# One FFN adapter packed into both halves of TensorE's array, its bias as an f16 product

**Trace summary.** How to read it: one execution, slowest core, us unless ns; L and a number is a source line. 1 busy time by engine, 2 the same in 40 slices (tenths; PEclk the granted TensorE clock), 3 DMA queues, 4 the chain that set the end, 5 groups by cost and what they waited for, 6 DMA issues and landing times.

```text
span 2145.8 us, 59260 instructions
## 1 busy us (share of the span) xinstructions
PE 1982.6 (92%) x25257; PEld 1283.6 (60%) x25257; DVE 1447.1 (67%) x3315; ACT 879.0 (41%) x1531; POOL 692.9 (32%) x902
## 2 busy tenths in 40 slices
PE   4889999999999999999999999999999999999966
PEld 2655747566574755657566574756657575565734
DVE  4668576776757667675776857677675766757563
ACT  3335344343434444344343534434343443434332
POOL 4253152432325232242522315233232523224030
PEclk9999999999999999999999999999999999999989
DMA  6213151231514223151331415223151422315020
GB/s 158 52 52 79 31 131 40 84 72 23 132 32 119 52 73 68 31 139 32 94 67 46 104 31 128 43 81 70 21 139 32 113 57 70 71 31 119 12 60 20
DMA packets 232989, 150.74 MB, mean 70 GB/s; under 512 B 153051, under 2 KB 203748, under 8 KB 232709
## 3 DMA queue, kind: packets, MB, share of 16 engines
q1 hardware_dynamic: 232726, 146.95, 28.8%
HBM read 36.98 MB, written 16.78 MB: 25 GB/s over the span
## 4 chain that ended last, share of the span: by engine, by line
PE 54%; DVE 15%; POOL 13%; SPq 6%; issue 6%; ACT 3%; DMA 2%; DVEq 1%; POOLq 0%; ACTq 0%
PE NS L1032 12%; PE ringF L1240 11%; PE ringA L1199 5%; SPq L433 4%; POOL QS L564 3%; DVE stats L1427 3%; PE ringF L1273 3%; PE ringF L1225 3%; POOL yout L564 3%; PE ringA L1099 3%; PE KV L1113 2%; DVE stage L1685 2%; POOL rstd L528 2%; PE ringA L1075 2%; PE ringF L926 2%
## 5 line engine op out<-in xcount | busy, mean ns | idle before, releaser
L1240 PE MATMUL ringF<-x,H 128*128 128x256 f16 x1536 | 237.9, 273 | 0.0
L1611 DVE TENSOR_REDUCE mx<-ringA 128x8 f32<-128x512 f32 x256 | 174.5, 682 | 62.7 <-PE ringA L1075 62.4
L714 ACT ACTIVATE E<-ringA,score_scale 128x512 f32<-128x512 f32 x256 | 174.3, 687 | 99.7 <-PE ringA L1099 99.6
L1240 PE MATMUL ringF<-H 128*128 128x128 f16 x1024 | 204.4, 220 | 1.4 <-DVE H L1696 1.4
L1662 DVE SCALAR_TENSOR_TENSOR X<-X,NS 128x320 f32<-128x320 f32 x160 | 78.1, 488 | 178.9 <-PE NS L1032 173.7
L926 PE MATMUL ringA<-xT,wqkv 128*128 128x512 f16 x768 | 176.5, 379 | 17.7 <-ACT QS L732 11.7
L722 ACT ACTIVATE E<-ringA,score_scale 128x512 f32<-128x512 f32 x256 | 158.8, 686 | 73.3 <-PE ringA L1130 73.3
L1225 PE MATMUL ringF<-wd,x2T 128*128 128x512 f16 x768 | 185.9, 380 | 2.1 <-DMA x2T<-x 0.5
L525 POOL TENSOR_SCALAR vtmp<-mv,eps_ffn 128x8 f32<-128x8 f32 x15 | 4.8, 318 | 551.6 <-DVE mv L1433 551.6
L1597 DVE TENSOR_REDUCE mx<-ringA 128x1 f32<-128x512 f32 x256 | 160.1, 682 | 28.7 <-PE ringA L1066 28.7
L525 POOL TENSOR_SCALAR vtmp<-mv,eps_ln 128x8 f32<-128x8 f32 x31 | 9.7, 312 | 496.4 <-DVE mv L1433 496.2
(11 more groups left out here) (276 smaller groups left out, 4337.7 us busy)
## 6 DMA issues: line engine op xcount, KB each, us to landing
KS<-stage SPq DMA_DIRECT2D x384, 64.0 KB, 2.0
QS<-stage SPq DMA_DIRECT2D x384, 64.0 KB, 2.0
xin<-in_L_attn_x_dram SPq DMA_DIRECT2D x16, 1024.0 KB, 10.8
xres<-in_L_attn_x_dram SPq DMA_DIRECT2D x16, 1024.0 KB, 8.0
out_dram<-yout SPq DMA_DIRECT2D x15, 1024.0 KB, 5.5
QS<-LB SPq DMA_DIRECT2D x16, 512.0 KB, 4.4
out_dram<-yout SPq DMA_DIRECT2D x2, 512.0 KB, 2.9
E<-in_L_attn_w_qkv_dram SPq DMA_DIRECT2D x1, 768.0 KB, 6.9
```

Of the source, the lines that this page charges most:

```text
L714: A(E[:, k % ESLOTS, :], ps[:, :], ACT.Exp, scale=score_scale[:, 0:1]).then_inc(freed["s3"].sem, 1)
L1240: ins = MM(dst, H[:, a, t, own], src, start=first and i == 0, stop=last and i >= 3, skip_group_check=True)
L1611: V_.reduce_max(mx1[:, t, 8 * h:8 * h + 8], take(b, "m1", k)[:, :].rearrange("p (a m) -> p a m", a=8), AX.X)\
```

**Old kernel.**

| | before |
|---|---|
| time, median of 3 runs | 2150.28 us (2149.67 to 2157.32) |
| profiled execution, own time | 2147.61 us |
| span of the profile | 2145.8 us |
| PE busy | 1982.6 us (92%) |
| DVE busy | 1447.1 us (67%) |
| ACT busy | 879.0 us (41%) |
| POOL busy | 692.9 us (32%) |
| chain that ended last | PE 54%, DVE 15%, POOL 13%, SPq 6%, issue 6% |
| mean granted clock of TensorE | 0.99 of full speed |

**Task.**

```python
base = jnp.einsum('btd,do->bto', x, W_base) + b_base
h = jax.nn.relu(jnp.einsum('btd,edh->ebth', x, Wd1) + bd1[:, None, None, :])
recon = jnp.einsum('ebth,ehd->ebtd', h, Wd2) + bd2[:, None, None, :]
losses = jnp.mean((recon - x[None]) ** 2, axis=(2, 3))
idx = jnp.argmin(losses, axis=0)
a = jax.nn.relu(jnp.einsum('btd,bdr->btr', x, Wa_down[idx]) + ba_down[idx][:, None, :])
adapter_out = jnp.einsum('btr,bro->bto', a, Wa_up[idx]) + ba_up[idx][:, None, :]
return base + adapter_out
```

**Change tried.** The adapter's weights and hidden values are laid out on both halves of the 128 partitions. In the down-projection, tokens 0 to 511 go to columns 0 to 63 of the array and tokens 512 to 1023 to columns 64 to 127, into one bank, and ScalarE evicts it in one activation of 128 partitions. In the up-projection, rows 0 to 63 serve tiles 0 to 3 and rows 64 to 127 serve tiles 4 to 7, in two different banks. The bias leaves the f32 product and becomes a product of two f16 rows (high and low part) with a tile of ones. The base products of a bank and the adapted part are separate calls; base bank 0 is issued ahead of the adapter, and the output banks hold tiles (0, 1), (4, 5), (2, 3), (6, 7). VectorE's statistics move to the last two thin steps, and the setup prepares the doubled weights and the bias rows. In the diff, "..." stands for left-out parts: semaphore counts, buffer views and waits that follow from the rest.

```diff
-        bdownT = sb("bdownT", [HID, NE])
-        wup = sb("wup", [HID + 1, NE, C])
+        bdownT = sb("bdownT", [P, NE])
+        wup = sb("wup", [P, NE, C])
+        upb16 = sb("upb16", [2, NE, C], F16)
...
-        usel = sb("usel", [HID + 1, C])
-        bsel = sb("bsel", [HID, 1])
-        hid = sb("hid", [HID + 1, N])
+        usel = sb("usel", [P, C])
+        ubsel = sb("ubsel", [2, C], F16)
+        bsel = sb("bsel", [P, 1])
+        hid = sb("hid", [P, HALF])
...
-                  + [("dn", k) for k in range(2)] + [("ff", k) for k in range(4)])
+                  + [("dn", 0)] + [("ff", k) for k in range(4)])
+        FF_TILES = ((0, 1), (4, 5), (2, 3), (6, 7))
...
-            load(wup[HID:HID + 1, :, :], ba_up.rearrange("(a e) c -> a e c", a=1))
-            load(f_bb, b_base.rearrange("(a c) -> a c", a=1))
+            load(wup[HID:P, :, :], Wa_up.rearrange("e r c -> r e c"))
+            load(f_bu, ba_up)
+            load(f_bb, b_base.rearrange("(a c) -> a c", a=1).to_broadcast([NE, C]))
...
+                if first(b):
+                    sp.wait_ge(s_setp.sem, POOL_DONE)
+                    for row, half in enumerate((bu_hi, bu_lo)):
+                        sp.dma_start(upb16[row:row + 1, :, :], half).then_inc(s_upb.sem, 16)
...
-                step(pool.tensor_tensor(wup[HID:HID + 1, :, :], wup[HID:HID + 1, :, :],
-                                        f_bb.unsqueeze(1).to_broadcast([1, NE, C]), ALU.add))
-                step(pool.tensor_scalar(wup[:, :, :], wup[:, :, :], inv_w[0:HID + 1, 2:3], None, ALU.mult))
+                step(pool.tensor_tensor(f_bu, f_bu, f_bb, ALU.add))
+                step(pool.tensor_scalar(f_bu, f_bu, inv_w[0:NE, 2:3], None, ALU.mult))
+                step(pool.tensor_copy(bu_hi, f_bu))
+                step(pool.tensor_tensor(bu_lo, f_bu, bu_hi, ALU.subtract))
+                step(pool.tensor_scalar(wup[:, :, :], wup[:, :, :], inv_w[:, 2:3], None, ALU.mult))
...
-                for k in range(2):
-                    if k == 0:
-                        act.wait_ge(sel.sem, sel.at(b, 3))
-                    A(hid[0:HID, k * HALF:(k + 1) * HALF], take(b, "dn", k)[0:HID, :], ACT.Relu,
-                      scale=scale_w[0:HID, 3:4], bias=bsel[:, 0:1]).then_inc(freed["dn"].sem, 1)
+                act.wait_ge(sel.sem, sel.at(b, 2))
+                A(hid[:, :], take(b, "dn", 0)[:, :], ACT.Relu, scale=scale_w[:, 3:4], bias=bsel[:, 0:1])\
+                    .then_inc(freed["dn"].sem, 1)
...
-                A(yout[:, 2 * k:2 * k + 2, :], take(b, "ff", k)[:, :].rearrange("p (t c) -> p t c", t=2), ACT.Copy)\
+                t0 = FF_TILES[k][0]
+                A(yout[:, t0:t0 + 2, :], take(b, "ff", k)[:, :].rearrange("p (t c) -> p t c", t=2), ACT.Copy)\
                     .then_inc(freed["ff"].sem, 1)
...
-                    TR(ringF[1][0:HID, 16:24], f_bd, identf[0:NE, 0:NE])
+                    for h in range(2):
+                        MM(ringF[1][h * HID:(h + 1) * HID, 16:24], f_bd, identf[0:NE, 0:NE], start=True, stop=True)
                     for k in range(KC):
                         MM(ringF[1][:, C:2 * C], onesm, f_base[:, k, :], start=k == 0, stop=k == KC - 1)
                     for e in range(NE):
-                        for k in range(KC):
-                            ins = MM(ringF[1][0:HID, 32 + e:33 + e], f_dn[:, k, e * HID:(e + 1) * HID], onesf[:, 0:1],
-                                     start=k == 0, stop=k == KC - 1)
+                        for h in range(2):
+                            for k in range(KC):
+                                ins = MM(ringF[1][h * HID:(h + 1) * HID, 32 + e:33 + e], f_dn[:, k, e * HID:(e + 1) * HID],
+                                         onesf[:, 0:1], start=k == 0, stop=k == KC - 1)
...
-                if with_ffn:
-                    ffn(b - 1, i)
+                if with_ffn and i in (1, 2):
+                    ffn_base(b - 1, i + 1)
+                elif with_ffn:
+                    ffn_adapted(b - 1, i // 3)
...
-                pe.wait_ge(sel.sem, sel.at(b, 3))
-                for k in range(2):
-                    ps = get(b, "dn", k)
-                    done(three(ps[0:HID, :], lambda a, kc: dsel[:, a, kc, :],
-                               lambda a, kc: x2T[:, 4 * k:4 * k + 4, a, kc, :]), "dn")
-
-            def ffn_bank(b, k):
-                if k:
-                    get(b, "ff", k)
-                else:
-                    pe.wait_ge(freed["dn"].sem, freed["dn"].at(b, 2))
-
-            def ffn_part(b, k, i, part):
-
-                t = 2 * k + i
-                reg = bank("ff", k)[:, i * C:(i + 1) * C]
-                for n in range(2 * part, 2 * part + 2):
-                    kc, (a, c) = n // 3, PASSES[n % 3]
-                    if n < 3 * KC:
-                        MM(reg, x2T[:, t, a, kc, :], wbase[:, c, kc, :], start=n == 0, stop=False)
-                    elif n == 3 * KC:
-                        ins = MM(reg, hid[:, t * P:(t + 1) * P], usel[:, :], start=False, stop=True)
+
+                pe.wait_ge(sel.sem, sel.at(b, 1))
+                ps = get(b, "dn", 0)
+                n = 0
+                for kc in range(KC):
+                    for a, c in PASSES:
+                        for h in range(2):
+                            ins = MM(ps[h * HID:(h + 1) * HID, :], dsel[:, a, kc, :], x2T[:, 4 * h:4 * h + 4, c, kc, :],
+                                     start=n == 0, stop=n == 3 * KC - 1)
+                        n += 1
+                done(ins, "dn")
+
+            def ffn_base(b, k):
+
+                ps = get(b, "ff", k)
+                for i, t in enumerate(FF_TILES[k]):
+                    n = 0
+                    for kc in range(KC):
+                        for a, c in PASSES:
+                            MM(ps[:, i * C:(i + 1) * C], x2T[:, t, a, kc, :], wbase[:, c, kc, :], start=i == 0 and n == 0,
+                               stop=False, skip_group_check=True)
+                            n += 1
+
+            def ffn_adapted(b, m):
+
+                pe.wait_ge(sel.sem, sel.at(b, 4))
+                pe.wait_ge(freed["dn"].sem, freed["dn"].at(b, 1))
+                regs = lambda i: [bank("ff", 2 * m + h)[:, i * C:(i + 1) * C] for h in range(2)]
+                for i in range(2):
+                    for reg in regs(i):
+                        MM(reg, ones16[0:2, :], ubsel[:, :], start=False, stop=False, skip_group_check=True)
+                for i in range(2):
+                    c0 = (2 * m + i) * P
+                    for h, reg in enumerate(regs(i)):
+                        r = slice(h * HID, (h + 1) * HID)
+                        ins = MM(reg, hid[r, c0:c0 + P], usel[r, :], start=False, stop=True, skip_group_check=True)
                         if i == 1:
                             done(ins, "ff")
...
+                        ffn_base(b - 1, 0)
                         adapter(b - 1)
...
-                        ffn(b - 1, 0)
+                        ffn_base(b - 1, 1)
...
-                    thin(b, i, ffn_too and i > 0)
+                    thin(b, i, ffn_too)
...
-            keep_warm(512, 14)
+            keep_warm(512, 3)
+            ffn_base(B - 1, 0)
+            keep_warm(512, 9)
             adapter(B - 1)
-            for k in range(4):
-                ffn(B - 1, k)
+            ffn_base(B - 1, 1)
+            ffn_adapted(B - 1, 0)
+            ffn_base(B - 1, 2)
+            ffn_base(B - 1, 3)
+            ffn_adapted(B - 1, 1)
...
+            def ffn_statistics(b, k):
+                dve.wait_ge(freed["ff"].sem, freed["ff"].at(b, k + 1))
+                for t in FF_TILES[k]:
+                    V_.bn_stats(stats[:, 3, t, :], yout[:, t, :]).then_inc(st_done[3].sem, 1)
...
+            step(amx(amax[0:NE, 4:5], yout[0:NE, 0:2, :], AX.XY))
+            V_.tensor_tensor(amax[0:NE, 2:3], amax[0:NE, 2:3], amax[0:NE, 4:5], ALU.max)
...
-                V_.tensor_copy(bdownT[:, :], ringF[1][0:HID, 16:24])
+                V_.tensor_copy(bdownT[:, :], ringF[1][:, 16:24])
...
+                    dve.wait_ge(s_upb.sem, 32)
                 expert = V_.value_load(idx8[0:1, 0:1], min_val=0, max_val=NE - 1)
                 V_.tensor_copy(dsel[:, :, :, :].rearrange("p a k h -> p (a k h)"),
                                wdown[:, bass.ds(expert, 1), :, :, :].rearrange("p e a k h -> p (e a k h)")).then_inc(sel.sem, 1)
+                V_.tensor_copy(bsel[:, :], bdownT[:, bass.ds(expert, 1)]).then_inc(sel.sem, 1)
+                V_.tensor_copy(ubsel[:, :], upb16[:, bass.ds(expert, 1), :].rearrange("p e c -> p (e c)")).then_inc(sel.sem, 1)
                 V_.tensor_copy(usel[:, :], wup[:, bass.ds(expert, 1), :].rearrange("p e c -> p (e c)")).then_inc(sel.sem, 1)
-                V_.tensor_copy(bsel[:, :], bdownT[:, bass.ds(expert, 1)]).then_inc(sel.sem, 1)
...
-                    if ffn:
-                        token_statistics(b - 1, 3, yout, freed["ff"], 2, range(2 * i, 2 * i + 2))
```

(41 more changed lines are left out.)

**Predicted.** PE, busy 92% of the span, was taken as the bound, VectorE limiting the rest. 2150 - 39 (15 batches at 2.6) - 1 (last batch) + 2 (setup) = 2112 us, plus 2 for VectorE's chain: 2114, between 2102 and 2134.

**Outcome.** The kernel now needs 1.6% less time.

The changed kernel takes 2115.61 us (median of 4 runs, 2112.14 to 2121.68) against 2150.20 us for the kernel before (also a median of 4); the ratio is 0.9841, with a 95% interval of 0.9826 to 0.9856. The profiled execution took 2112.14 us and spans 2110.4 us.

What follows compares the result with a forecast made beforehand.

Steps and rivals of the forecast that it cites:

- Down-projection on two column halves: In batches 1 to 15, twelve down-projection products on two disjoint column halves take 1.3 instead of 2.6 us: minus 1.3.
- Up-projection on two row halves: Eight products paired on row halves take 1.75 instead of 3.5 us if they overlap; bias adds 0.9; net minus 0.85.
- Waits: Base product 0, now before the adapter, covers its 0.63 us wait for the router's copies: minus 0.6 us per batch.
- three terms: Per batch: down-projection minus 1.3, up-projection with bias products net minus 0.85, wait for the router's copies minus 0.6 us.
- VectorE's chain: Reciprocals, Z, statistics and Yblk copies, about 10 us from the first thin product, barely fit the shorter PE work; 2 us added.
- Setup: Before the batches, the setup gains bias loads, a maximum and small products: 2 us more.
- Tail: Last batch: PE saves about 4 us, but output halves queue on GpSimd and warm-up is longer: about 1 us less.
- The way to a slower kernel: Neither kind of pair overlaps, so only the bias products are new on PE, 0.9 us in 16 batches: 2164 us; slower 0.03.
- its estimate of 2138 us for lost row overlap: If only the up-projection's row halves fail to overlap, 1.75 us per batch comes back: about 2138 us.

**Why the prediction was right.**

The forecast was 2114 us, between 2102 and 2134; the changed kernel takes 2115.6 us against 2150.2. The main cause is the packing. With both packings undone and the bias products left out, the new order alone took 2142.05 us; the packed kernel without the bias products took 2102.29 us. Packing is worth 39.8 us, the bias products that it needs take 13.3 of them back, and the order with what else changed brings about 8. The executions without the bias products spread over 14 us, so 39.8 and 13.3 are good to several microseconds; the stage around the change (from the first half of the last Newton-Schulz step to the first attend product) gives 2.65 and 0.73 us a batch, 42 and 12 us in 16. Per batch 2.45 us were gained where 2.6 were forecast, and that nearness is in part luck: two terms missed by about half a microsecond each, in opposite directions.

- **Down-projection on two column halves: right.** The prediction gave it 1.3 us a batch, from twelve products of 0.22 us and from the overlap of the 32-column products. The stretch of the twelve products fell from 2.71 to 1.42 us, and with all twelve on one column half the stage was 1.28 us longer and the kernel took 2133.63 us.
- **Up-projection on two row halves: the mechanism was right, a term was mis-sized.** Whether products that write the same columns from different row halves overlap was the open point. They do: with all of them on one row half, four take 1.92 us instead of 1.06, and the stage is 1.7 us longer. But the prediction put the packed products at 1.75 us a batch and the bias at 0.9, where the traces have 2.12 and 1.07. An f32 product stands as two records of 0.216 us; in each call the next pair of records starts 0.32 us after the first, and a call's four bias products start 0.11 to 0.12 us apart but the first up-projection product only 0.2 us after the last, 0.54 us instead of 0.44. The group behind a call starts 0.3 us after its last pair. Against 3.5 us before, the net gain is 0.3 us a batch, not 0.85.
- **Waits: right in kind, too small.** The prediction counted the 0.63 us wait for the router's copies as 0.6 gained, and its 2.6 us in all are 0.15 less than its three terms add up to, so it left the waits about 0.45. The stage lost 2.47 us; 1.29 and 0.3 of it are PE work, so waits and their order brought about 0.9 us. The kernel with only the new order says the same: its stage is 0.55 us shorter than before, though its up-projection takes 0.3 us more. The prediction missed half of that, and the miss made good what the up-projection fell short, which is why 2.6 us forecast and 2.45 measured lie so near. With the adapter put back before base product 0, the stage was 0.43 us longer, so that pair accounts for half of the 0.9.
- **VectorE's chain: right.** It was named as the limit that the shorter PE work barely fits. In the changed kernel Yblk is ready at 2012.88 and the first attend product starts at 2013.12 us, so PE still sets the end of the stage. Without the bias products PE is freed of 1.07 us in the stage, gains 0.73 and waits 0.29 us for Yblk. The 2 us a kernel that were added for this chain are not seen.
- **Setup: not seen.** Two microseconds more were forecast. The first attend product of batch 0 is at 134.55 instead of 134.89 us. But single profiles do not resolve this: in the six variants of the changed kernel, with the same setup, it stands between 131.2 and 137.6 us. The one-row add of 2048 elements, which took GpSimd 4.53 us, is gone, but it stood behind this mark, at 139.88 us.
- **Tail: wrong sign.** One microsecond less was forecast, and it is 1.7 us longer (97.3 for 95.6). From the router's first step to the last up-projection record, PE takes 1.1 us less, not 4: the adapter starts 3.9 us after that step instead of 3.0, as it stands behind nine warm-up products now and it starts 2 us after its weights are ready, and base product 2 waits 0.68 us for ScalarE to empty its bank. The two output halves then queue on GpSimd, 1.3 us more, as forecast. The other 1.5 us come ahead of the router (69.2 us from the first attend product instead of 67.7), where the order of PE's work did not change. The granted clock there was 0.88 against 0.90; three variants of the changed kernel with 0.90 there took 68.5 to 68.9 us. So at most half of the 1.5 us goes with the clock of this one profile, and the cause of the rest is open.

The way to a slower kernel was put at 2164 us, if neither pair overlapped. With every up-projection product on one row half, and the column halves still in use, the kernel took 2182.33 us, 66.7 more than the changed one. The prediction's 1.75 us a batch for this overlap was right in size: 1.70 were measured, 27 us in 16 batches. The other 40 us or so go with the granted clock, which fell to 0.50 in 12 busy stretches, 102 us in all, in and just behind the thin stages of the profile. The prediction had no term for the clock, so its estimate of 2138 us for lost row overlap was 44 us short.

The Trainium skill, "TensorE: Matmul & The Clock Gate", section "The mechanism", states that products at different row groups of the array overlap, with starts about 4 ns apart. The trace agrees on the overlap; its starts are 7 ns apart on the two row halves, and 3 ns apart on the two column halves.

**What to carry to other kernels.**

Where the profile shows products of 64 rows or 64 columns one after another at full price (here 0.216 us a record), pairs on different halves of the array can share one slot, as here. But count what packing needs beside it: here the bias products ate a third of what the packing brought. Time the pieces by undoing each so that it cannot overlap at all; a mere change of issue order left four of six pairs overlapping. Look at the granted clock of each experiment before its time is read as the price of a lost overlap.

**What the runs showed of the hardware that was not expected.**

- **Products of two column halves are not held to program order.** With six products of one half issued ahead of six of the other, the starts form two series of the usual steps (0.24, then 0.216 us): the other half's first started at 0.462 us, beside the third of the first half at 0.456, and 1.87 us were needed where one shared slot would have given 2.4. The Trainium skill, "TensorE: Matmul & The Clock Gate", section "The mechanism", says that matmuls start and end in strict program order. This trace has starts that contradict it, and the measurement decides.
- **The clock can fall with no idle time on PE.** With the up-projection on one row half the granted clock dropped from 1.00 to 0.50 (1.2 GHz) in or at the end of the busy thin stage in 12 of 15 batches of the profile, with PE busy throughout the 7 us ahead of each fall, and all four executions had a mean of 0.966 to 0.969 against 0.984 to 0.989. The changed kernel ran the same products in pairs in the same place at 1.00. With the bias products left out and the down-projection unpacked too, the same products on one half ran at 1.00 in all thin stages. Which property of the work counts was not tried further and stays open.
- **The first 64-row products of a call cost more.** On one row half the second record of each up-projection call starts 0.32 us after the first and the later ones 0.216 us apart; on both halves the pairs of records have the same steps. The 65-row product before the change had 0.22 us there. That is 0.1 us a call, and its cause was not tried.
